# A four-layer graph network kernel: rows of every 56th edge tile fetched row by row by SyncE instead of by GpSimd's indirect gather

## The edit

Of each later pass 12 tiles (120, 176, ..., 736) are no longer gathered by GpSimd. SyncE loads their 128 row numbers into registers, 32 at a time, and issues one transfer of one row for each into one of three landing buffers (in `vw`, which the attention pass is done with). When the ring slot is free, SyncE moves the landing buffer into it with one SBUF to SBUF transfer. The row numbers come from `rows_d` in a small load at the end of the attention pass, and VectorE turns them into integers. The order on SyncE is: fetch tile j, then move tile j - 1. The loops over the 784 tiles on TensorE and ScalarE, which were hardware loops unrolled eightfold, are now written out in full, since the waits differ from tile to tile. The semaphores of the ring's rows are shared by the three passes.

```diff
--- before.py
+++ after.py
@@ -65,6 +65,7 @@
 PARTS = [(a, min(a + 13, NODE_TILES)) for a in range(0, NODE_TILES, 13)]
 H_PARTS = 2
 
+FETCHED = range(120, EDGE_TILES, 56)
 NO_NODE = 1 << 20
 LOWEST = -3.0e38
 ACCW = F + HEADS + 1
@@ -241,6 +242,9 @@
         hotT = ring[:, 0:4, :].rearrange("p (k a) f -> p k (a f)", k=2)
         prod = ring[:, 4:8, :].rearrange("p (k a) f -> p k (a f)", k=2)
         hot0 = onehot[:].rearrange("p (k j) i -> p k j i", k=2)
+        fetched_f = rel_of[0:len(FETCHED), 0:2 * P]
+        fetched_row = src_of[0:len(FETCHED), 0:2 * P]
+        landing = vw[:].rearrange("p k j f -> p (k j) f")
         relB = shared[:, 0:2 * QUAD * P].rearrange("p (k e) -> p k e", k=2)
         w2 = shared[:, 0:RELS * F].rearrange("p (q f) -> p q f", q=RELS)
         w3 = shared[:, RELS * F:2 * RELS * F].rearrange("p (q f) -> p q f", q=RELS)
@@ -313,6 +317,7 @@
         s_zeroed = sem("s_zeroed")
         s_t1 = sem("s_t1")
         s_extra_hot = sem("s_extra_hot")
+        s_fetched_f = sem("s_fetched_f")
 
 
 
@@ -328,12 +333,14 @@
                   exp=sem("sm_exp"), turned_w=sem("sm_turned_w"), weights=sem("sm_weights"), drop=sem("sm_drop"),
                   factor=sem("sm_factor"))
 
-        def gsems(name):
-
-            return dict(rows=sems(name + "_rows", RING), onehot=sem(name + "_onehot"),
-                        summed=sem(name + "_summed"), added=sem(name + "_added"), kept=sem(name + "_kept"))
-
-        g1, gr2, gr3 = gsems("g1"), gsems("g2"), gsems("g3")
+        g_rows = sems("g_rows", RING)
+
+        def gsems(name, before):
+
+            return dict(rows=g_rows, rounds=before, onehot=sem(name + "_onehot"),
+                        fetched=sems(name + "_fetched", 3), placed=sem(name + "_placed"), summed=sem(name + "_summed"), added=sem(name + "_added"), kept=sem(name + "_kept"))
+
+        g1, gr2, gr3 = gsems("g1", 0), gsems("g2", 1), gsems("g3", 2)
 
         def dsems(name, *more):
 
@@ -354,6 +361,14 @@
 
 
         mark = {}
+
+        def landed(eng, q, s):
+
+            if s in FETCHED:
+                eng.wait_ge(q["placed"], 16 * (FETCHED.index(s) + 1))
+            else:
+                gathered = [t for t in range(s % RING, EDGE_TILES, RING) if t not in FETCHED]
+                eng.wait_ge(q["rows"][s % RING], 16 * (gathered.index(s) + 1 + q["rounds"] * len(gathered)))
 
         def table_waits(d):
 
@@ -738,6 +753,8 @@
 
 
             v.wait_ge(a0["added"], STEPS)
+            v.wait_ge(s_fetched_f, 16)
+            link(v.tensor_copy(fetched_row, fetched_f), "fetched_row")
             SUMh = SUMS[:, :, 0:F]
             den = SUMS[:, :, F:F + HEADS]
             deg = SUMS[:, :, F + HEADS]
@@ -929,8 +946,9 @@
                     if s % GROUP == 0 and s >= RING:
                         for free in consumed:
                             g.wait_ge(free, s + GROUP - RING)
-                    g.indirect_dma_start(ring[:, k, 0:width], None, table,
-                                         bass.IndirectOffsetOnAxis(ap=row_of[:, kind, s:s + 1], axis=0)).then_inc(q["rows"][k], 16)
+                    if s not in FETCHED:
+                        g.indirect_dma_start(ring[:, k, 0:width], None, table,
+                                             bass.IndirectOffsetOnAxis(ap=row_of[:, kind, s:s + 1], axis=0)).then_inc(q["rows"][k], 16)
 
             def table_written(d):
                 for stored, n in table_waits(d):
@@ -1142,7 +1160,7 @@
             def keep(q, where, width, done):
 
                 def body(s, k, r, at):
-                    a.wait_ge(q["rows"][k], 16 * (r + 1))
+                    landed(a, q, s)
                     at_least(a, done, s)
                     a.activation(where[:, bass.ds(at, 1), 0:width], ring[:, k, 0:width].rearrange("p (a f) -> p a f", a=1),
                                  ACT.Copy).then_inc(done, 1)
@@ -1152,7 +1170,11 @@
             a.activation(dtmp[:, 0, :], dtmp[:, 0, :], ACT.Sqrt).then_inc(act_step, 1)
 
             def pass_rows(q, width):
-                staged(a, EDGE_TILES, RING, [(0, keep(q, keep_g, width, q["kept"]))], {0: keep_slots})
+                keep_rows = keep(q, keep_g, width, q["kept"])
+                for s in range(EDGE_TILES):
+                    if s % RING == 0:
+                        at = keep_slots(s, RING)
+                    keep_rows(s, s % RING, s // RING, at[s % RING])
 
             def turned_copy(p):
                 def body(b, k, r, n):
@@ -1446,11 +1468,12 @@
             def sum_pass(g, hot, width):
                 def gathered(s, k, r):
                     t.wait_ge(g["onehot"], s + 1)
-                    t.wait_ge(g["rows"][k], 16 * (r + 1))
+                    landed(t, g, s)
                     at_least(t, g["added"], s - RING + 1)
                     t.matmul(ps[k][:, 0:width], onehot[:, k, :], ring[:, k, 0:width], start=True, stop=True).then_inc(g["summed"], 1)
 
-                staged(t, EDGE_TILES, RING, [(0, gathered)])
+                for s in range(EDGE_TILES):
+                    gathered(s, s % RING, s // RING)
                 t.wait_ge(g["kept"], EDGE_TILES)
                 t.wait_ge(s_extra_hot, hot)
                 extra_products(g, width, onehot_x, lambda i, j, at: keep_g[:, bass.ds(at[i], 1), 0:width].rearrange(
@@ -1496,6 +1519,38 @@
 
         @block.sync
         def _(sp):
+            row_regs = [sp.alloc_register(f"row{k}") for k in range(32)]
+
+            def fetch(q, table, width, kind, j):
+
+                if j >= 3:
+                    sp.wait_ge(q["placed"], 16 * (j - 2))
+                for p in range(0, P, 32):
+                    sp.reg_load(row_regs, fetched_row[j:j + 1, kind * P + p:kind * P + p + 32])
+                    for i, reg in enumerate(row_regs):
+                        row = sp.snap(reg, min_val=0, max_val=NPAD * (RELS if kind else 1) - 1)
+                        sp.dma_start(landing[p + i:p + i + 1, j % 3, 0:width], table[bass.ds(row, 1), :]).then_inc(q["fetched"][j % 3], 16)
+
+            def place(q, width, consumed, j):
+
+                s = FETCHED[j]
+                sp.wait_ge(q["fetched"][j % 3], 16 * P * (j // 3 + 1))
+                for free in consumed:
+                    sp.wait_ge(free, s - RING + 1)
+                at_least(sp, q["placed"], 16 * j)
+                sp.dma_start(ring[:, s % RING, 0:width], landing[:, j % 3, 0:width]).then_inc(q["placed"], 16)
+
+            def fetch_pass(q, table, width, kind, consumed):
+                for j in range(len(FETCHED) + 1):
+                    if j < len(FETCHED):
+                        fetch(q, table, width, kind, j)
+                    if j:
+                        place(q, width, consumed, j - 1)
+
+            def table_written(d):
+                for stored, n in table_waits(d):
+                    sp.wait_ge(stored, n)
+
             full = (NODE_TILES - 1) * P
             sp.wait_ge(s_const, 2)
             c6 = (CHUNKS - 1) * P * P
@@ -1589,6 +1644,8 @@
                     sp.dma_start(tile[:], tile_d.rearrange("(a k) b -> a k b", a=1)).then_inc(s_tile, 16)
                 at_least(sp, q0["hot"], i - 1)
                 sp.dma_start(relB[:, i % 2, :], bass.AP(rel_d.tensor, i * QUAD * P, [[0, P], [1, QUAD * P]])).then_inc(q0["spread"][i % 2], 16)
+            sp.wait_ge(a0["onehot"], QUADS)
+            sp.dma_start(fetched_f, rows_d[FETCHED[0]:FETCHED[-1] + 1:FETCHED.step, P:3 * P]).then_inc(s_fetched_f, 16)
             sp.wait_ge(q0["hot"], QUADS)
             sp.dma_start(w2, W2.rearrange("r d f -> d r f")).then_inc(s_rel_w, 16)
             sp.dma_start(w3, W3.rearrange("r d f -> d r f")).then_inc(s_rel_w, 16)
@@ -1597,9 +1654,16 @@
             for n, (a, b) in enumerate(PARTS[H_PARTS:] + PARTS[:H_PARTS]):
                 sp.wait_ge(s_t1, n + 1)
                 sp.dma_start(t1[:, a:b, :], Tst[:, a:b, :]).then_inc(s_t1d, 16)
+            sp.wait_ge(dve_step, mark["fetched_row"])
+            sp.wait_ge(s_t1d, 16 * len(PARTS))
+            fetch_pass(g1, t1_d, F + 1, 0, [g1["summed"], g1["kept"]])
             store(d2, t2_d.rearrange("(n r) f -> n (r f)", r=RELS), rel_out, [d2["dve"], d2["act"]])
+            table_written(d2)
+            fetch_pass(gr2, t2_d, F, 1, [gr2["summed"], gr2["kept"]])
             store(d3, t3_d.rearrange("(n r) f -> n (r f)", r=RELS), rel_out, [d3["dve"], d3["act"]])
 
+            table_written(d3)
+            fetch_pass(gr3, t3_d, F, 1, [gr3["summed"], gr3["kept"]])
             tiles = out[0:full, :].rearrange("(t p) f -> p t f", p=P)
             cuts = [XBATCH // 2, 3 * XBATCH // 4, XBATCH]
             a = 0
```

## The program it belongs to

```python
h = relu(layernorm(x)); x = x + L0(h)   # attention: softmax over the edges of a node, 4 heads
h = relu(layernorm(x)); x = x + L1(h)   # below: m_j = norm * (x_j + x_j * x_i @ W1.T + b), summed by destination
h = relu(layernorm(x)); x = x + L2(h)   # h_all = einsum('nd,rdf->nrf', h, W2); msg = h_all[src, rel] * norm * sigmoid(gate)
h = relu(layernorm(x)); x = x + L3(h)   # m = feat[src] @ W3[rel]; neigh = segment_sum(m, dst)
# L1, L2 and L3 each end in a sum over edges:
out = jax.ops.segment_sum(msg[src (, rel)], dst, num_segments=6250)
```

## The kernel as it stood

| | before |
|---|---|
| median of 3 runs | 4560.45 us (4560.33 to 4561.41) |
| profiled execution | 4562.74 us, span 4560.9 us |
| GpSimd (POOL) busy | 3154.6 us, 69% |
| TensorE (PE) busy | 2942.3 us, 65%; granted clock 0.588 on average |
| VectorE (DVE) busy | 2403.2 us, 53% |
| ScalarE (ACT) busy | 1440.7 us, 32% |
| DMA, HBM | 396.55 MB in 197650 packets, mean 87 GB/s |

### Profiler output for the unedited kernel

One profiled execution on the slowest core, in us unless ns is written; L12 is line 12 of the kernel. 1 busy time (PEld: TensorE's weight loads), 2 busy tenths in 40 slices (PEclk: granted clock), 3 DMA queues, 4 the chain that ended last, 5 costly groups with the idle time before them and its releaser, 6 DMA issues.

```text
span 4560.9 us, 68317 instructions
## 1 busy us (share of the span) xinstructions
PE 2942.3 (65%) x9820; PEld 2060.2 (45%) x9820; DVE 2403.2 (53%) x7709; ACT 1440.7 (32%) x4393; POOL 3154.6 (69%) x3319
## 2 busy tenths in 40 slices
PE   5676667666546666666677666666668666666665
PEld 4566566556524444433444443444434344444444
DVE  4677777777644444444475444444446444444444
ACT  3344444444412222222274222222223222222221
POOL 4777777777357777777634777777772677777775
PEclk8667776777655555555586555555559555555555
DMA  5555555555132222222233121211124212122122
GB/s 163 155 158 156 156 158 156 157 154 156 42 68 53 53 53 53 53 53 53 44 125 132 53 53 52 53 53 52 53 52 182 88 53 52 52 53 52 52 53 67
DMA packets 197650, 396.55 MB, mean 87 GB/s; under 512 B 59750, under 2 KB 91774, under 8 KB 197502
## 3 DMA queue, kind: packets, MB, share of 16 engines
q0 software_dynamic: 115568, 264.75, 22.6%
q1 hardware_dynamic: 80462, 129.51, 8.8%
q10 hardware_dynamic: 1472, 0.72, 0.1%
HBM read 327.24 MB, written 67.50 MB: 87 GB/s over the span
## 4 chain that ended last, share of the span: by engine, by line
PE 30%; DMA 28%; issue 16%; POOL 13%; DVE 9%; DVEq 3%; ACT 1%; ACTq 0%; POOLq 0%; SPq 0%
DMA ring<-t_d,row_of 25%; PE ps L1451 18%; POOL ring L932 8%; POOL arena L951 5%; DVE SUMS L710 3%; PE ps L1347 3%; DMA arena<-qv_d,src_of 2%; PE ps L1388 2%; PE ps L1478 2%; PE ps L1479 2%; DVE SUMS L656 1%; DVEq L648 1%; PE ps L1416 1%; DVEq L710 1%; PE ps L1277 1%
## 5 line engine op out<-in xcount | busy, mean ns | idle before, releaser
L932 POOL DMA_INDIRECT ring<-t_d,row_of x2352 | 2219.9, 944 | 866.6 <-issue 394.6
L1451 PE MATMUL ps<-ring,onehot 128*128 128x128 f32 (+1 forms) x4704 | 1855.0, 498 | 1142.8 <-DVE SUMS L710 579.8
L1451 PEld LDWEIGHTS ps<-ring,onehot 128*128 128x128 f32 x4704 | 1178.6, 311 | 1820.2 <-DVE SUMS L710 968.0
L1147 ACT ACTIVATE arena<-ring 128x128 f32 (+1 forms) x2352 | 730.3, 311 | 2249.3 <-DMA ring<-t_d,row_of 2249.3
L710 DVE TENSOR_TENSOR SUMS<-SUMS,ps 128x128 f32 (+1 forms) x2352 | 679.7, 289 | 1332.0 <-PE ps L1451 1326.6
L951 POOL DMA_INDIRECT arena<-qv_d,src_of x832 | 812.2, 976 | 264.6 <-issue 221.5
L510 DVE TENSOR_SCALAR onehot<-iota_row,col 128x128 f32<-128x128 f32 x2352 | 753.7, 321 | 346.3 <-PE ps L1451 344.0
L1347 PE MATMUL ps<-big,ring 128*128 x1664 | 352.5, 378 | 252.7 <-DVE ring L577 251.6
L1347 PEld LDWEIGHTS ps<-big,ring 128*128 128x128 f32 x1664 | 304.2, 274 | 288.8 <-issue 288.1
L1388 PE MATMUL ps<-vw,onehot 128*128 128x133 f32 x1664 | 357.8, 381 | 62.8 <-DVE SUMS L656 58.2
L1073 ACT ACTIVATE onehot<-iota_row,rel_of 128x128 f32<-128x128 f32 x832 | 264.5, 389 | 359.4 <-PE ps L1388 359.4
(11 more groups left out here) (207 smaller groups left out, 1471.9 us busy)
## 6 DMA issues: line engine op xcount, KB each, us to landing
shared<-rel_d SPq DMA_DIRECT2D x208, 256.0 KB, 3.5
t_d<-arena SPq DMA_DIRECT2D x98, 512.0 KB, 2.6
ring<-t_d,row_of POOLq DMA_INDIRECT x2352, 2.5
arena<-qv_d,src_of POOLq DMA_INDIRECT x832
qv_d<-arena SPq DMA_DIRECT2D x24, 256.0 KB, 2.1
t_d<-arena SPq DMA_DIRECT2D x3, 838.5 KB, 13.9
own<-own_d SPq DMA_DIRECT2D x104, 16.2 KB
out<-X SPq DMA_DIRECT2D x1, 1600.0 KB
```

Source lines behind the costliest of these rows:

```text
L932: g.indirect_dma_start(ring[:, k, 0:width], None, table, bass.IndirectOffsetOnAxis(ap=row_of[:, kind, s:s + 1], axis=0)).then_inc(q["rows" ...
L1147: a.activation(where[:, bass.ds(at, 1), 0:width], ring[:, k, 0:width].rearrange("p (a f) -> p a f", a=1), ACT.Copy).then_inc(done, 1)
L1451: t.matmul(ps[k][:, 0:width], onehot[:, k, :], ring[:, k, 0:width], start=True, stop=True).then_inc(g["summed"], 1)
```

## Timing with the edit

The kernel now needs 0.79% less time.

| | before | after |
|---|---|---|
| median | 4560.93 us (4560.33 to 4562.47, 4 runs) | 4525.38 us (4522.15 to 4527.66, 4 runs) |
| ratio | | 0.9921, 95% interval 0.9909 to 0.9932 |
| profiled execution's span | 4560.9 us | 4520.3 us |
| L1, L2, L3: first gather to last | 977.7, 977.6, 977.5 us | 964.5, 962.8, 968.6 us |

A forecast was written before the change was run, and what follows sets the result against it. The prediction took GpSimd's gathers, 1.244 us each, to set the pace of the three later passes, with SyncE just keeping up. Likeliest: 4560.5 - 44.8 + about 5 = 4521 us, range 4511 to 4680 us.

The forecast's parts named there:

- The direction: Whole kernel: faster by over 0.2%, chance 0.60.
- the large term: GpSimd in the three later passes: 36 gathers fewer at 1.244 us each take 44.8 us off the path.
- SyncE keeps up: SyncE between two fetched tiles: 128 rows at 0.44 to 0.53 us and one move fit into 55 gathers, 68.4 us.
- the limit: SyncE's row fetches: at most 0.53 us for a row, to fit 128 rows and one move into 68.4 us.
- The danger that it named: SyncE's row fetches: at 0.6 us a row the period is 77 us, kernel about 4825 us; chance of slower 0.34.
- The small term: Attention pass's end and ring moves: about 5 us added back for small load, copy (1 to 2 us) and late moves.

The follow-up runs named there:

- the two-input form: The change with VectorE's one-hot of L1 and L3 computed by an instruction with two tensor inputs instead of one; 4524.0 us against 4566.7, ratio 0.9908.

## Looking back

### Why the prediction was right, and where its terms were off

**The direction, and the large term.** The prediction took the three later passes to be paced by GpSimd at 1.244 us for a gather, and 36 gathers fewer to be worth 44.8 us (in the trace a gather follows the last one after 1.249 us, which makes 45.0). It held, and this is the main cause of the measured outcome: with the 36 gathers simply left out, no transfers in their place, the kernel took 4521.7 us against 4561.2 (ratio 0.9918, 0.9904 to 0.9931), and the change itself 4525.4 against 4560.9 (0.9921, 0.9909 to 0.9932). SyncE's row transfers cost nothing on the path: added to the kernel before, with nothing removed, they gave 4559.3 us against 4561.2 (0.9989 to 1.0007), and the three passes lasted 977.6 to 977.8 us, as before.

**SyncE keeps up.** The prediction put a row, with its share of a register load, at 0.44 to 0.53 us and the limit at 0.53. It measured 0.49 us: 128 rows with their four register loads took about 63 us. In a row are 225 ns for the transfer (the 0.25 us of a small fixed transfer was the better row to go by, not the 0.33 us of a whole tile), 44 + 29 ns of addressing, 67 ns as its share of a register load (2146 ns for 32), and about 0.12 us between these instructions, where the prediction had put 0.05 us without a row that shows it. With the move, one tile takes SyncE 63.5 to 64 us, and 55 gathers take 68.7.

**The danger that it named was the right one, and near.** The prediction said that a SyncE whose period is longer than the gathers' would turn the gain into a loss. With every 48th tile instead of every 56th, SyncE's period was 64.0 us where 47 gathers take 58.7, GpSimd stood still 10 times a pass for about 5 us, and the kernel took 4665.9 us (one run), 105 slower than before. With 56 the margin is 5 us in a period of 69.

**The small term was put down to the wrong things.** The prediction added about 5 us back, for the small load and copy of row numbers and for moves that come late. The copy put 0.3 us on the chain (the instructions and waits that ended last, followed back), the load nothing, and no move came late: no gather of the three passes started more than 1.4 us after the last one. What came back was 7.3 us in gathers: 189 of 2316 took over 960 ns instead of 944, and all but the first of each pass had a VectorE one-hot running at their start, which had begun just before. Such a gather ended 814 to 819 ns after the one-hot's end, in the change and with a longer form of the one-hot alike. The prediction left the writing-out of TensorE's and ScalarE's loops out of its sum. That part alone, with all gathers on GpSimd, cost 10.9 us (4572.1 against 4561.2; ratio 1.0013 to 1.0033), 8.3 of it in such gathers. With only TensorE's loop written out the time was as before (0.9993 to 1.0011) and 12 gathers of 2352 were delayed, so ScalarE's loop has a part in it. Why is open: the traces show that its copies then start 0.14 us sooner after the gather, not what makes them. So the prediction's net of 39.8 us came near the measured 35.6 partly by luck: its 5 us stood for costs that were hardly there, and the cost that was there it had not listed.

**Something else was gained.** The loads of W2 and W3 used to be issued right at the end of the attention gathers. The small load was put ahead of them, behind a wait for the end of ScalarE's one-hots, and so they moved back by 43 us. SyncE's timeline before, and then after (start us, us):

```profile
1162.55 0.39 SPq L1593 DMA_DIRECT2D shared<-in_L_gnn_weight  x1
1162.98 0.58 SPq L1594 DMA_DIRECT2D shared<-in_L_gnn_W  x1
```

```profile
1205.91 0.39 SPq L1650 DMA_DIRECT2D shared<-in_L_gnn_weight  x1
1206.35 0.58 SPq L1651 DMA_DIRECT2D shared<-in_L_gnn_W  x1
```

The last attention gather's way to its landing, in the chain of waits of before, and then of after (start us, us, what):

```profile
1163.72 6.82 DMA arena<-qv_d,src_of
```

```profile
1161.43 4.43 DMA arena<-qv_d,src_of
```

It is so in the profiles of all eight kernels: 6.5 to 8.5 us in the four that issue those loads early, 4.2 to 4.4 in the four that wait. Between before and after it is 2.4 us on the chain. No run moved these loads alone.

**The sum.** 45.0 us of gathers, less 7.3 of delayed ones, plus 2.4 for the last landing, makes 40.1. The two profiled executions differ by 40.6. The medians differ by 35.6, and their interval (31 to 42) holds the sum; the profiled execution of after is the fastest of its four. The agreement is partly luck, as the two traces split the 40.6 us otherwise: the first gather of the L1 pass starts 6.0 us sooner, the three passes are 36.9 us shorter from first gather to last (the sum has 37.7), and the stretches between and behind them give 2.3 us back. The part ahead of the L1 pass is the one that is not settled: its first gather starts at 1275, 1275, 1276 and 1281 us in the four profiles with the later W2 and W3 loads, and at 1281, 1281, 1281 and 1284 us in the other four. That is 5 us on average, of which 2.4 are accounted for; whether the rest belongs to those loads or to chance is open.

### What to carry to other kernels

Here one engine issued a gather per tile at a steady 1.25 us and nothing else was near its limit (TensorE, the busiest other engine, was busy 148 of 240 us), and a gather taken from it was worth its whole slot: the L2 pass, which had the fewest delayed gathers, was 14.8 us shorter for 12 of them, where 12 x 1.249 = 15.0. In such a case the engine that takes the gathers over has a budget that can be worked out ahead: slots between two such tiles against rows times the cost of a row. Work out both, because beyond the budget the loss was steep here (35.6 us gained at every 56th tile, 105 lost at every 48th). And cost the parts of a diff that only make it possible, such as a loop written out: here that part alone cost 10.9 us, a quarter of what the change could have brought.

### What the runs showed of the hardware

- When a one-hot of VectorE (from SBUF to SBUF) had begun 40 to 140 ns before a GpSimd gather, in the L3 pass of the change, one of the two took longer than its usual 281 or 944 ns (all 404 cases), by how far ahead the one-hot had begun. Gathers whose one-hot of 281 ns had begun 100 to 140 ns ahead ended 816 ns after the one-hot's end (median; 118 of 130 such gathers took over 960 ns instead of 944, with medians of 966 and 988). With the two-input form, the nine gathers whose one-hot (346 ns, median of the nine) had begun 100 to 120 ns ahead took 1057 ns (median). A one-hot that began 60 to 80 ns ahead took 318 to 339 ns instead of 281, in all 113 such cases, and the gather took 944 ns (median); the one-hot ended 257 ns after the gather's start, 687 ns before the gather's end. Where the point between the two lies differs by form: with the weighted one-hot of L2, of 342 ns, which has a second operation, none of the 97 gathers whose one-hot began 100 to 140 ns ahead took over 947 ns, and the one-hot ended at +257 ns there too. What the two instructions share, no run here shows.
- A transfer of one row of 512 bytes, addressed from a register, held SyncE's sequencer for 225 ns (224 to 340 in 4608 of them, with a median of 225 in each quarter, so the time did not grow over the run), and one followed the next after 0.416 us. The gathers beside them stayed at 944 ns where the loops were as before. Of the 4608, 1207 began while a one-hot was running; they took 225 ns too (median, 276 at most).
- Loading 32 registers took 2146 ns on SyncE, 67 ns each; 8 took 548 ns on ScalarE, 69 ns each.
- Two loads of 512 KB issued within 1.3 us before an indirect gather of 128 rows went with a longer way to its landing, 6.5 to 8.5 us in four kernels instead of 4.2 to 4.4 in the four others.
